# A second weight load in two halves at other places in the queue, a signal ahead of a load, and a smaller identity

## What was changed

The load of the second category's weights, 1 MB between x tiles 2 and 3 on SyncE's queue, becomes two loads of 512 KB: one right behind x tile 0 and ahead of the wait for the table of sorted batches, one behind x tile 3. Each has its own semaphore, and GpSimd waits for both. For the third category GpSimd waits for the bias and signals `s_w` before it issues the fifth category's weights and biases, not after. The identity tile is 128 x 128 and not four copies of it; the addition reads it with a stride of zero over the four blocks.

```diff
-        ident = sb("ident", [128, KT, 128], f32)
+        ident = sb("ident", [128, 128], f32)
...
+        def ones_on(n):
+
+            t = ident[:, :]
+            return bass.AP(t.tensor, t.offset, [list(t.ap[0]), [0, n], [1, 128]])
...
+            def w1_load(h):
+                eng.dma_start(raw(1, 2 * h, 2 * h + 2), W[1, :, 2 * h * D:(2 * h + 2) * D]).then_inc(s_w1[h], 16)
+
...
             x_load(eng, 0, bass.ds(eng.snap(first, min_val=0, max_val=B - 1), 1))
+            w1_load(0)
             eng.wait_ge(s_tab, 1)
...
             for i in range(1, AHEAD):
                 load(i)
-                if i == 2:
-                    eng.dma_start(wr[:, 1, :], W[1, :, :]).then_inc(s_w1, 16)
+                if i == 3:
+                    w1_load(1)
...
-            eng.memset(ident[:, :, :], 0.0).then_inc(s_cst, 1)
+            eng.memset(ident[:, :], 0.0).then_inc(s_cst, 1)
             eng.wait_ge(s_cst, 1)
-            eng.affine_select(out=ident[:, :, :], in_=ident[:, :, :], compare_op=ALU.not_equal, fill=1.0,
-                              base=0, pattern=[[0, KT], [-1, 128]], channel_multiplier=1).then_inc(s_cst, 1)
+            eng.affine_select(out=ident[:, :], in_=ident[:, :], compare_op=ALU.not_equal, fill=1.0,
+                              base=0, pattern=[[-1, 128]], channel_multiplier=1).then_inc(s_cst, 1)
...
-                eng.tensor_tensor(eye, eye, ident[:, 0:1, :], ALU.add).then_inc(s_ri, 1)
+                eng.tensor_tensor(eye, eye, ones_on(1), ALU.add).then_inc(s_ri, 1)
...
-                    eng.wait_ge(s_w1, 16)
+                    eng.wait_ge(s_w1[0], 16)
+                    eng.wait_ge(s_w1[1], 16)
...
-                eng.tensor_tensor(eye, eye, ident[:, :, :], ALU.add).then_inc(s_ri, 1)
+                eng.tensor_tensor(eye, eye, ones_on(KT), ALU.add).then_inc(s_ri, 1)
...
                     eng.wait_ge(s_wp, 2)
-                    load(4)
                     eng.wait_ge(s_bb[0], 16)
                     eng.sem_inc(s_w, 1)
+                    load(4)
```

More of the change, by code:

```diff
@@ L93, in cond_resid @@
         s_w0 = [sem(f"s_w0{i}") for i in range(2)]
-        s_w1 = sem("s_w1")
+        s_w1 = [sem(f"s_w1{i}") for i in range(2)]
         s_wr = [sem(f"s_wr{i}") for i in range(NR)]
```

## What the kernel has to compute

```python
def _L0_cond_ref(x, cat_ids, W, b):
    selected_W = W[cat_ids]
    selected_b = b[cat_ids]
    ...
    return jnp.einsum('bti,bio->bto', x, selected_W) + selected_b[:, None, :]
x = x + _L0_cond_ref(x, itok_B_0_30, L0_cond_W, L0_cond_b)
```

## The kernel as it stood

| what | value |
|---|---|
| median of 3 runs | 366.11 us (363.87 to 366.8) |
| profiled execution, its own time | 365.86 us |
| its span | 363.7 us |
| PE busy | 354.8 us, 98% |
| POOL (GpSimd) busy | 270.9 us, 74% |
| VectorE, ScalarE busy | 172.3 us, 146.8 us |
| granted TensorE clock | 0.998 |
| DMA | 109.54 MB, mean 301 GB/s |

### Its profile

One profiled execution on the slowest core, in us unless ns is written; L12 is line 12 of the kernel. 1 busy time (PEld: TensorE's weight loads), 2 busy tenths in 40 slices (PEclk: granted clock), 3 DMA queues, 4 the chain that ended last, 5 costly groups with the idle time before them and its releaser, 6 DMA issues.

```text
span 363.7 us, 7350 instructions
## 1 busy us (share of the span) xinstructions
PE 354.8 (98%) x1552; PEld 289.6 (80%) x1552; DVE 172.3 (47%) x279; ACT 146.8 (40%) x262; POOL 270.9 (74%) x147
## 2 busy tenths in 40 slices
PE   7799999999999999999999999999999999999996
PEld 2677888888888888888888888888888888888884
DVE  7355454444544544544544544544544544544542
ACT  4444444434443343433433433433534343434420
POOL 5299999999458598799982999799988899934000
PEclk9999999999999999999999999999999999999999
DMA  5999999899976999789998799979998998965632
GB/s 195 298 311 371 388 361 328 307 367 369 322 248 246 350 316 319 265 319 373 337 328 289 253 377 329 324 267 379 359 322 288 355 361 298 334 207 182 199 114 89
DMA packets 42968, 109.54 MB, mean 301 GB/s; under 512 B 4785, under 2 KB 4786, under 8 KB 38066
## 3 DMA queue, kind: packets, MB, share of 16 engines
q1 hardware_dynamic: 37010, 68.17, 52.4%
q0 software_dynamic: 5632, 39.85, 31.9%
q10 hardware_dynamic: 288, 1.05, 0.8%
HBM read 75.50 MB, written 33.55 MB: 300 GB/s over the span
## 4 chain that ended last, share of the span: by engine, by line
PE 89%; DMA 4%; POOL 3%; issue 2%; DVE 0%; ACTq 0%; DVEq 0%; POOLq 0%
PE pA L416 89%; DMA bb<-bias 3%; DMA wr<-w 1%; POOL wl L235 1%; POOL wh L231 1%; POOL wr L208 1%; POOL wr L218 0%; POOL bb L131 0%; POOL wr L199 0%; DVE os L352 0%; ACTq L255 0%; DVEq L352 0%; POOLq L247 0%; POOLq L221 0%
## 5 line engine op out<-in xcount | busy, mean ns | idle before, releaser
L352 DVE TENSOR_TENSOR os<-pA,bb 128x512 f32<-128x512 f32 x128 | 88.6, 693 | 182.2 <-PE pA L416 179.0
L267 ACT ACTIVATE xh<-xs 128x512 fp32r<-128x512 f32 x127 | 80.3, 633 | 199.8 <-PE pA L416 119.1
L235 POOL TENSOR_TENSOR wl<-wr,wh 128x2048 fp32r<-128x2048 f32 x31 | 143.3, 4622 | 2.6
L416 PE MATMUL pA<-wh,xl 128*128 x512 | 137.3, 390 | 3.2 <-DVE xl L321 2.4
L416 PE MATMUL pA<-wh,xh 128*128 x512 | 137.4, 390 | 0.3 <-issue 0.3
L416 PE MATMUL pA<-wl,xh 128*128 x512 | 137.0, 389 | 0.0
L416 PEld LDWEIGHTS pA<-wh,xl 128*128 128x128 f32 x512 | 96.0, 188 | 23.9 <-issue 4.1
L416 PEld LDWEIGHTS pA<-wh,xh 128*128 128x128 f32 x512 | 96.2, 188 | 21.2 <-issue 1.4
L416 PEld LDWEIGHTS pA<-wl,xh 128*128 128x128 f32 x512 | 96.1, 188 | 20.0
L321 DVE TENSOR_TENSOR xl<-pT,xh 128x512 fp32r<-128x512 f32 x127 | 86.4, 681 | 4.2 <-ACT pT L270 4.2
L231 POOL TENSOR_SCALAR wh<-wr 128x2048 fp32r<-128x2048 f32 x31 | 59.5, 1919 | 37.8 <-PE pA L416 36.0
(11 more groups left out here) (41 smaller groups left out, 10.5 us busy)
## 6 DMA issues: line engine op xcount, KB each, us to landing
xs<-xt SPq DMA_DIRECT2D x128, 256.0 KB, 5.2
out<-os SPq DMA_DIRECT2D x128, 256.0 KB, 4.9
wr<-w POOLq DMA_DIRECT2D x30, 1024.0 KB, 7.5
bb<-bias POOLq DMA_DIRECT2D x7, 1024.0 KB, 9.4
wr<-w ACTq DMA_DIRECT2D x2, 512.0 KB, 4.4
wr<-w SPq DMA_DIRECT2D x1, 1024.0 KB, 8.5
bb<-bias POOLq DMA_DIRECT2D x2, 256.0 KB, 7.9
bb<-bias POOLq DMA_DIRECT2D x1, 512.0 KB, 10.2
```

What stands on the lines that cost most here:

```text
L235: eng.tensor_tensor(wl[:, at], wr[:, c % NR, :], wh[:, at].bitcast(f32), ALU.subtract).then_inc(s_wp if c < 3 else s_w, 1)
L267: eng.activation(xh[:, i % NH, :, :], xs[:, i % NX, :, :], ACT.Copy).then_inc(s_xh, 1)
L352: eng.tensor_tensor(os[:, i % NO, :], pA[i % NA][:, :], bb[:, bass.ds(at, D)], ALU.add).then_inc(s_fin, 1)
L416: mm = eng.matmul(pA[i % NA][:, :], xp[:, i % NH, k, :], wp[:, bass.ds(at + k * D, D)], start=(n == 0), stop=(n == 3 * KT - 1))
```

## Forecast, written ahead of the run

The prediction took TensorE to bound the kernel, busy 354.8 of 363.7 us. Terms of 2.0 + 0.1 us and perhaps 0.2 us more took 2.3 us off 366.1, giving 363.8 us, range 362.1 to 365.8.

## Timing with the edit

The kernel now needs 0.51% less time.

| | before | after |
|---|---|---|
| median of 20 runs | 366.31 us (363.35 to 368.02) | 364.06 us (362.92 to 366.04) |
| ratio after/before | | 0.9949, 95% interval 0.9929 to 0.997 |
| the profiled execution, its own time | 365.86 us | 364.64 us |
| its span | 363.7 us | 362.5 us |
| PE busy | 354.8 us | 355.5 us |

The change makes the kernel 0.5% faster, between 0.3% and 0.7%. The medians are 2.25 us apart, the two profiled executions only 1.22 us: the profiled one of before was 0.45 us quicker than its median, that of after 0.58 us slower than its own.

What follows compares the result with a forecast made beforehand.

Steps and rivals of the forecast that it cites:

- TensorE can recover only its holes in the first 40 us: TensorE's waits before batch 3 (2.39 us) and batch 9 (0.86 us): together 3.25 us, the ceiling of the gain.
- Tile 3 comes in time for batch 3 at 12 to 13 us: x tile 3, before at about 16.66 us, should land near 12 to 13 us, in time for batch 3.
- The second half lands at 13.5 to 14.5 us, 2 us sooner than the 1 MB load: Second half of the second weights: less ahead of it, landing near 13.5 to 14.5 us instead of 16.03, 2 us sooner.
- Batch 6, the first of the second category, finds its weights in time: Start of the second category on TensorE: its weights should be there in time for batch 6; no separate size given.
- The end moves as the weights' landing moves: Kernel's end moves as much as the second weights' landing, up to the 3.25 us ceiling, if tile 3 comes early too.
- The earlier signal saves 0.1 us at most, the small identity nothing: On GpSimd: signalling before the next load saves 0.1 us, as the bias lands at 36.14 either way; small identity saves nothing.
- The sum of 2.3 us: Whole kernel: 2.0 + 0.1 us, with perhaps 0.2 us more from the gap's contents, off 366.1 us.
- The way to the other side: First half shares DMA engines, delaying batches 0 and 1 by 1 us: about 367.1 us; slower by over 1%: 0.05.

## Review

### Why the prediction came out near, and which of its steps did not hold

The main cause of the gain is the first half of the second category's weights (the second weights), loaded in a stretch in which the DMA engines stood nearly empty (2 GB/s from 6.25 to 7.5 us before, 282 GB/s after). With the loads otherwise in their old order that is worth 1.7 us at GpSimd (16.08 to 14.40). It brings forward a chain: second weights, GpSimd's work on them, the bias loads that GpSimd issues behind it, the third category's first batch (batch 9). By three traces with the weights loaded as before and three with them loaded as in the change, batch 9 starts at 36.87 and 35.03 us on average, 1.8 us apart. In nine traces the span less batch 9's start is 327.3 to 327.5 us. The gap's worth by itself shows where only the second half went back to its old place ahead of tile 3: GpSimd starts on the second weights at 14.40 us against 16.08 before, and the kernel takes 363.44 us, at a ratio of 0.993 to before. With both halves behind tile 3, the gap left empty, it takes 367.38 us, more than before (ratio 1.0037), though tile 3 is early and TensorE doesn't wait ahead of batch 3.

Point by point:

- **TensorE can recover only its holes in the first 40 us.** Right: PE has no waits behind them in either kernel, and all traces run the same length from batch 9 on.
- **Tile 3 comes in time for batch 3 at 12 to 13 us.** It landed as forecast: ScalarE's copy starts at 13.03 us. But TensorE still waited 0.47 us ahead of batch 3. VectorE serves the first eviction ahead of tile 3's rest, and that eviction waited for the first bias until 15.51 us; the rest of tile 3 was ready only at 16.80 us. This use of the first bias was missing from the prediction.
- **The second half lands at 13.5 to 14.5 us, 2 us sooner than the 1 MB load.** This step failed: it landed at 15.58 us, 0.45 sooner. By three traces of either kind GpSimd started 0.76 us sooner. The gap gave about what was forecast (1.7 us), but tile 3 ahead of the second half was taken as free. With the second half ahead of tile 3, GpSimd starts at 14.40 us instead of 15.67, and the kernel takes 363.44 us. The first bias, on GpSimd's queue, was left out of the account too: with the biases of categories 0 to 3 left out and all else as in the change GpSimd starts at 14.16 us, 1.51 us sooner than with them. The Trainium skill, "DMA: Bandwidth & Descriptors", section "Issuing engines are not separate DMA queues", says that loads started by different engines run on the same 16 DMA engines and interleave; by that number the trace agrees.
- **Batch 6, the first of the second category, finds its weights in time.** This failed in its outcome: TensorE waited 1.07 us ahead of it, not for the weights but for the second bias, issued at 17.52 and landed 8.85 us later. With the biases of categories 0 to 3 left out batch 6 starts at 25.32 us without a hole, and the kernel takes 363.33 us.
- **The end moves as the weights' landing moves.** The direction was right, the size was not. In the two profiled executions the landing moved 0.45 us and batch 9 1.23 us, on the average of three traces of either kind GpSimd's start 0.76 and batch 9 1.8 us. The bias loads go with it: the third took 9.2 to 9.3 us to land in the three traces with the weights loaded as in the change, against 10.2 to 10.4 in the three with them loaded as before. So its time goes with the weights' loading, and batch 9 gains by it beyond what the landing gives, but what makes the load faster stays open. The prediction's time from the landing of the weights to the issue of the third bias, 9.4 us, is 9.9 in its own rows (16.03 to 25.95); nothing hangs on it.
- **The earlier signal saves 0.1 us at most, the small identity nothing.** Right as far as the runs tell. With both and the weights loaded as before the kernel took 366.3 us, ratio 1.0013 (0.9983 to 1.0044); there the bias lands long after the issues, so that an early signal had nothing to save. In the changed kernel with the signal alone put back, batch 9 started at 34.98 against 35.03 us, though the bias landed 0.2 us sooner; the medians, 364.85 against 364.23 us, don't part the two. GpSimd issued the fifth category's loads 0.67 us later than before (35.48 against 34.81), and that cost nothing.
- **The sum of 2.3 us.** The medians differ by 2.25 us, but by the interval of the ratio anything from 1.1 to 2.6 us fits, the two traces differ by 1.2 us, and batch 9 by 1.8 us on the average of three traces of either kind. The number was met with one term too large (the weights' landing) and one that was not foreseen (the shorter bias load): that it came out so near is luck, and no proof of its steps.
- **The way to the other side,** the first half delaying batches 0 and 1 by 1 us, did not come about: batch 1 starts at 10.97 us against 10.83, and tile 1's copy at 9.24 against 9.16.

### What to carry to other kernels

Look for the stretch in which the DMA engines are empty and move into it the load at the head of the longest chain; here the first half of a 1 MB load, moved into such a stretch, let GpSimd start 1.68 us sooner than in the trace of before, and moving the other half back at the same time left 0.35 us of it. Ask of each load that is put ahead of another what it costs the one behind: tile 3 cost the weights 1.3 us to save batch 3 half a microsecond that nobody needed. Small broadcast loads on another queue belong in that account, both as traffic and as the next thing waited for. And where the waits at stake are under 1 us, take more than one trace of each kernel: with the weights loaded as before, batch 9 started at 36.31, 37.14 and 37.16 us.

### What the runs showed of the hardware

- A signal of GpSimd that stands behind two DMA issues in the program reached TensorE at 34.98 us, while the row of the second issue runs from 34.99 to 35.54 us. With the weights loaded as before and the hole ahead of batch 3 filled it was the same: batch 9 at 37.14 us, the second issue's row from 37.17 to 37.70. The length of an issue row on POOL is not what a signal behind it waits for.
- With both halves behind tile 3, after 4.63 us without a matmul, the granted clock was at 0.50 (1.2 GHz) from 30 to 32 us, and 1.00 from 34 us on; the batch there took 4.37 us and not 2.72. The Trainium skill, "TensorE: Matmul & The Clock Gate", section "What's actually happening", has 1.2 GHz as the clock of an idle, cold TensorE, and this trace agrees. In the profiled execution of before, 2.39 us of idleness brought no such drop, but 7 of 17 of its runs had a mean clock of 0.995 or less; with the hole filled by nine matmuls none of 12 had. This left the median where it was, 366.33 against 366.58 us, ratio 0.9983 (0.9962 to 1.0004): the clock by itself explains little of the time of that kernel. That the loss was hidden behind the wait for the bias fits the traces, but no trace of the kernel before with the low clock was taken. With both halves behind tile 3 the clock does show in the time: the six runs with a mean clock of 0.995 or less have a median of 368.4 us, the other six one of 366.6.
- The second bias load, a broadcast of 256 KB, took 8.85 us to land after the change and 11.09 us with both halves behind tile 3, while the 1 MB of second weights took 8.5 us in the kernel before: the bytes of a load say little of its time here.
